# PSUM banks of the attention: four for maximum tiles and two for one-head score steps, in place of three shared pairs

**Trace summary.** One profiled execution on the slowest core, in us unless ns is written; L12 is line 12 of the kernel. 1 busy time (PEld: TensorE's weight loads), 2 busy tenths in 40 slices (PEclk: granted clock), 3 DMA queues, 4 the chain that ended last, 5 costly groups with the idle time before them and its releaser, 6 DMA issues. The chain is left out here.

```text
span 1828.7 us, 28220 instructions
## 1 busy us (share of the span) xinstructions
PE 1613.8 (88%) x10822; PEld 888.9 (49%) x10822; DVE 1314.2 (72%) x1832; ACT 948.5 (52%) x1354; POOL 618.1 (34%) x744
## 2 busy tenths in 40 slices
PE   4999948999999999975999999974899999999996
PEld 3888723334334333324788888861333433333332
DVE  6656467787777777715988888767777777777761
ACT  3555503666666666663444444420566566566564
POOL 1555501224224224241333333330132423423324
PEclk9999957999999999986999999986999999999998
DMA  3343285344534524013222221119442542533401
GB/s 107 128 140 117 99 154 74 84 59 88 102 46 94 106 37 105 2 42 122 86 70 70 70 68 61 59 41 139 87 69 36 127 73 42 134 61 53 89 2 47
DMA packets 118791, 145.89 MB, mean 80 GB/s; under 512 B 9728, under 2 KB 91776, under 8 KB 118400
## 3 DMA queue, kind: packets, MB, share of 16 engines
q1 hardware_dynamic: 118656, 144.09, 35.5%
HBM read 92.41 MB, written 50.86 MB: 78 GB/s over the span
## 5 line engine op out<-in xcount | busy, mean ns | idle before, releaser
L1117 DVE TENSOR_REDUCE a_max_in<-a_ps_ring 128x2 f32<-128x1024 f32 (+3 forms) x768 | 719.7, 951 | 222.5 <-PE a_ps_ring L1249 180.6
L1085 ACT ACTIVATE a_probs<-a_ps_ring 128x1024 f32<-128x1024 f32 (+3 forms) x768 | 609.1, 809 | 395.0 <-PE a_ps_ring L1227 393.1
L1227 PE MATMUL a_ps_ring<-a_q_stack,a_k_stack 99*128 99x512 bf16 (+3 forms) x1536 | 377.7, 329 | 40.3 <-DVE a_max_in L1117 29.2
L1245 PE MATMUL a_ps_ring<-a_k_stack,a_q_stack 96*128 96x512 bf16 (+3 forms) x1536 | 396.8, 343 | 5.0 <-DVE a_max_in L1117 3.9
L1004 POOL TENSOR_SCALAR_AFFINE_SELECT a_probs<-a_probs 128x512 f32<-128x512 f32 x256 | 162.6, 635 | 548.0 <-ACT a_probs L1085 547.9
L1266 PE MATMUL a_ps_pv<-a_probs,a_v 128*17 128x512 f32 (+3 forms) x3072 | 323.3, 492 | 12.6 <-POOL a_probs L1004 7.6
L697 PE MATMUL f_ps_up<-f_xT,f_up 128*128 128x512 f32 (+1 forms) x1152 | 290.1, 403 | 30.4 <-DVE f_hid L568 19.0
L1245 PEld LDWEIGHTS a_ps_ring<-a_k_stack,a_q_stack 96*128 96x128 bf16 x1536 | 116.5, 100 | 305.1 <-ACT a_probs L1085 144.8
L697 PEld LDWEIGHTS f_ps_up<-f_xT,f_up 128*128 128x128 f32 (+1 forms) x1152 | 213.5, 189 | 89.3 <-DVE f_hid L568 25.4
L422 POOL TENSOR_TENSOR f_hT<-f_hid,f_hT 128x512 fp32r<-128x512 f32 x112 | 163.8, 1480 | 220.8 <-ACT f_hT L478 220.8
L1227 PEld LDWEIGHTS a_ps_ring<-a_q_stack,a_k_stack 99*128 99x128 bf16 x1536 | 103.6, 97 | 173.5 <-DVE a_max_in L1117 126.0
(11 more groups left out here) (98 smaller groups left out, 1246.4 us busy)
## 6 DMA issues: line engine op xcount, KB each, us to landing
qk_parts<-f_parts SPq DMA_DIRECT2D x32, 768.0 KB, 5.9
a_q_stack<-qk_parts SPq DMA_DIRECT2D x192, 128.0 KB, 6.6
a_k_stack<-qk_parts SPq DMA_DIRECT2D x192, 128.0 KB, 7.1
values<-f_v_out SPq DMA_DIRECT2D x16, 544.0 KB, 4.3
a_v<-values SPq DMA_DIRECT2D x8, 1088.0 KB, 11.3
gate<-f_g_out SPq DMA_DIRECT2D x16, 512.0 KB, 3.0
a_g_in<-gate SPq DMA_DIRECT2D x32, 256.0 KB, 3.2
f_x_in<-in_x SPq DMA_DIRECT2D x8, 512.0 KB, 4.5
```

The source lines that it names most:

```text
L1085: nc.scalar.activation(probs[:, at:at + 2, 0:w], ps_ring[:, scores_ring(no), :, 0:w], ACT.Exp).then_inc(exp_done, 1)
L1117: nc.vector.tensor_reduce(max_in[:, gn % 2, piece, 2 * p:2 * p + 2, i], ps_ring[:, max_ring(no), :, 0:w], AX.X, ALU.max).then_inc(max_take ...
L1227: ins = nc.tensor.matmul(ps_ring[:, scores_ring(no), e, 0:w], k_stack[0:PRODUCTS + MAXROWS, head, j * P:(j + 1) * P], q_stack[0:PRODUCTS + ...
L1245: ins = nc.tensor.matmul(out[:, e, 0:w], q_stack[0:PRODUCTS, head, i * P:(i + 1) * P], k_stack[0:PRODUCTS, head, piece * BANK:piece * BANK ...
```

**Starting point.**

- median of 3 runs: 1826.95 us (1824.95 to 1829.57)
- the profiled execution: 1830.38 us, span 1828.7 us
- granted TensorE clock, mean: 0.951
- busy, share of span: PE 88%, DVE 72%, ACT 52%, POOL 34%
- DVE L1117 (row maxima), 768: 719.7 us busy, 222.5 idle before, 180.6 of it ended by L1249
- ACT L1085 (exponentials), 768: 609.1 us busy, 395.0 idle before, 393.1 of it ended by L1227
- PE L1227 (scores), 1536: 377.7 us, 40.3 idle before, 29.2 of it ended by DVE L1117
- PE L1245 (maximum tiles), 1536: 396.8 us, 5.0 idle before, 3.9 of it ended by DVE L1117

**Reference program.**

```python
scores = jnp.einsum('bhqd,bhkd->bhqk', q, k) * scale
causal = jnp.tril(jnp.ones((t, t), dtype=bool))
scores = jnp.where(causal, scores, jnp.finfo(scores.dtype).min)
attn = jax.nn.softmax(scores, axis=-1)
out = jnp.einsum('bhqk,bhkd->bhqd', attn, v)
```

**Modification.** The six banks of the ring become two pairs for maximum tiles, used in turn, and two single banks for scores, one per head of the slot. A score step's two products and its exponential are now signalled head by head, so there are two exponentials in a slot, each of one head; scores of a head wait for the exponential of the same head in the slot before, and a maximum tile for the reduction of the tile two before. Every other waiter on `exp_done` has its count doubled (in the loads of the stacks and in the mask too, left out below).

```diff
-RING = 3
+RING = 2
...
-    ps_ring = ps("ps_ring", [RING, 2])
+    ps_max = ps("ps_max", [RING, 2])
+    ps_exp = ps("ps_exp", [2])
...
-    def scores_ring(no):
-        return 2 * no % RING
-
-    def max_ring(no):
-        return (2 * (no - AHEAD) + 1) % RING
...
-            act.wait_ge(exp_full, no + 1)
             after(act, pv_done, step_no(b, g, s) + 1 - RP // HG)
-            nc.scalar.activation(probs[:, at:at + 2, 0:w], ps_ring[:, scores_ring(no), :, 0:w],
-                                 ACT.Exp).then_inc(exp_done, 1)
+            for e in range(2):
+                act.wait_ge(exp_full, 2 * no + e + 1)
+                nc.scalar.activation(probs[:, at + e, 0:w], ps_exp[:, e, 0:w], ACT.Exp).then_inc(exp_done, 1)
...
-            nc.vector.tensor_reduce(max_in[:, gn % 2, piece, 2 * p:2 * p + 2, i], ps_ring[:, max_ring(no), :, 0:w],
+            nc.vector.tensor_reduce(max_in[:, gn % 2, piece, 2 * p:2 * p + 2, i], ps_max[:, no % RING, :, 0:w],
                                     AX.X, ALU.max).then_inc(max_taken, 1)
...
-            before = no - 2 + AHEAD
-            if before < ALL:
-                pe.wait_ge(max_taken, before + 1)
-            else:
-                pe.wait_ge(exp_done, no - 2)
             for e in range(2):
                 head = g * HG + n % 2 * 2 + e
-                ins = nc.tensor.matmul(ps_ring[:, scores_ring(no), e, 0:w],
-                                       k_stack[0:PRODUCTS + MAXROWS, head, j * P:(j + 1) * P],
-                                       q_stack[0:PRODUCTS + MAXROWS, head, q0:q0 + w], start=True, stop=True)
-            ins.then_inc(exp_full, 1)
+                after(pe, exp_done, 2 * no + e - 1)
+                nc.tensor.matmul(ps_exp[:, e, 0:w], k_stack[0:PRODUCTS + MAXROWS, head, j * P:(j + 1) * P],
+                                 q_stack[0:PRODUCTS + MAXROWS, head, q0:q0 + w], start=True, stop=True).then_inc(exp_full, 1)
...
-            before = no - AHEAD - 1
-            if before >= 0:
-                pe.wait_ge(exp_done, before + 1)
-            elif no >= RING:
-                pe.wait_ge(max_taken, no - RING + 1)
-            out = ps_ring[:, max_ring(no)]
+            after(pe, max_taken, no - RING + 1)
+            out = ps_max[:, no % RING]
...
-                pe.wait_ge(exp_done, slot_no(b, g, 2 * s + 1) + 1)
+                pe.wait_ge(exp_done, 2 * slot_no(b, g, 2 * s + 1) + 2)
```

More of the change, by code:

```diff
@@ L928, in load_stack @@
             if b:
-                sp.wait_ge(exp_done, slot_no(b - 1, g, SLOTS - 1) + 1)
+                sp.wait_ge(exp_done, 2 * slot_no(b - 1, g, SLOTS - 1) + 2)
             heads = slice(g % 2 * HG, g % 2 * HG + HG)
@@ L1001, in mask @@
             at = s * HG % RP
-            pool.wait_ge(exp_done, slot_no(b, g, 2 * s + 1) + 1)
+            pool.wait_ge(exp_done, 2 * slot_no(b, g, 2 * s + 1) + 2)
             block_ = probs[:, at:at + HG, 0:P]
```

**Estimate beforehand.** No engine was taken as full; buffer waits set PE's pace. A pair's path of 2.85 us, less 0.05, gave 2.80 against 2.74, 23 us over 384 pairs; less some 8 us, about +15: 1842 us, range 1798 to 1884.

**Outcome.** Run time went up by 4.9%.

The changed kernel takes 1914.62 us (median of 5 runs, 1913.4 to 1916.73) against 1824.95 us for the kernel before on the same chip: 1.0486 times as long, 95% interval 1.0472 to 1.0501, about 90 us slower.

The account below looks back on a forecast made before the run.

Parts of the forecast that it names:

- the likeliest case: Whole kernel: the change makes it slower, chance 0.55, against faster 0.32 and within 0.3% 0.13.
- two burdens: Attention passes: scores lose a slot of lead, waiting for the same head's last exponential; doubled exponentials add 131 us ScalarE work.
- net 15: Whole program: about +15 us, from 23 us slower on the loop's path and some 8 us given back by PE.
- The path of a pair of slots: Attention loop, from one odd slot's second exponential to the next's: 2.85 us, against 2.74 before the change.
- overlap: Path of a pair: overlap of fill and release may return about 0.05 us, leaving 2.80 us.
- small products hidden in waits: PE's small products, partly hidden in its wait before even slots, give back some 8 us.
- The undiscounted sum: Path of a pair of slots before anything is taken off: 2.85 us.
- Three terms: Path of a pair: second head's scores 0.26 and weigh 0.89; maximum tile 0.32; next scores 0.16 plus 0.21 until ScalarE.
- one too long: Path of a pair: two exponentials in a row on ScalarE, 1.01 us.
- a wait that the prediction had taken off the path: Attention loop: VectorE's transposes were said to leave the path together with its reductions; no separate size given.
- The second burden: ScalarE: each exponential becomes two, with a fixed part of 0.17 us, 768 x 0.17 = 131 us more work.
- strongest case for faster: Loop without VectorE's coupling: a pair nears PE's own 2.5 to 2.65 us, time near 1785 us; faster has chance 0.32.

**Why the prediction was wrong.**

The direction was right (slower was the likeliest case), but the size was not: 1842 us with a range up to 1884 was forecast and 1914.62 us measured, 90 us over the kernel before and not 15.

The main cause of the measured outcome is the wait of a head's scores for the same head's exponential of the slot just before. With each slot's exponential split in two and nothing else changed, the kernel before took 1825.74 us; with this wait added it took 1916.45 us, as slow as the whole change. The prediction named this wait as one of two burdens. Its price was the step that failed, in the middle and at the end of a pass, and what it left out at the start of a pass adds to it.

- **The middle of a pass, 39 us where net 15 were forecast for everything.** The path of a pair of slots was added up as 2.85 us, and then 0.05 us was taken off for overlap and 8 us for small products hidden in waits. The trace shows neither: it has 2.857 us per pair in a 400 us stretch, against 2.740 before. The undiscounted sum was close partly by luck. Over the 140 pairs of that stretch, the starts and ends in the trace give, on average, 1.21 us from ScalarE's end to the start of the maximum tile (counted: 1.15), 0.35 from there to the next slot's first scores (0.32), 0.42 until ScalarE begins (0.37), and 0.87 for two exponentials in a row (1.01). Three terms were too short by 0.14 us together, and one too long by as much. Of the first, 0.05 us is a wait that the prediction had taken off the path: the weighing waits 7.0 us in these 400 us for VectorE's transposes (17.1 us in the whole program), and in the same stretch of the kernel before it never does.
- **The end of a pass, 26 us, forecast as nothing.** The sum took all 768 slots as alike. In the last 34 slots of each pass there are no maximum tiles; the kernel before gave the scores all three pairs there and took 63.8 us for both ends, the changed kernel leaves four banks idle and takes 89.6 us. With the scores turned through three pairs there, and nothing else changed, both ends take 62.9 us. One of the changed kernel's two ends also ran in part at the lower TensorE clock and took 5.7 us longer than the other (47.6 against 41.9 us), so about 6 of the 26 us go with the clock; the run with three pairs kept the full clock.
- **The start of a pass, 19 us, not looked at.** The first 34 maximum tiles had three pairs and now have two, while the score banks stand empty. With the empty banks lent to them, the start falls from 86.6 to 65.8 us.

The second burden, 131 us more of ScalarE work from the doubled exponentials, was put too large, and by itself it is no cause: split exponentials alone took 1825.74 us against 1825.98 (ratio 0.9997, 0.9983 to 1.001). No run has the wait without the split, so how much the two together cost more than the wait alone is open. Busy time rose by 47 us in that run and 64 us in the changed kernel, since two exponentials in a row overlap: two of 512 columns take 1.09 us and not 2 x 0.595. The Trainium skill, ScalarE: Activation LUTs, section What ACT_TABLE_LOAD costs, puts this overlap at about 93 ns; the trace agrees, with 2 x 0.595 - 1.09 = 0.10 us.

The prediction's strongest case for faster was that maximum tiles freed from the shared ring let the loop come near PE's own work. This gain was real but small: with the wait in place, banks of their own shorten the middle of both passes from 1023.2 to 1004.6 us. The two-deep ring of these banks costs as much at the start. So the exchange gave VectorE's side a lead it could use little, and took from ScalarE's side the lead that kept it fed.

**What to carry to other kernels.**

When PSUM banks are divided anew, count for each consumer how many items its producer may be ahead. Where one item is lost, write down the chain that this closes (here: exponential, second head's scores, weighing, maximum tile, next scores, exponential) and add it up from rows. Do this for each phase of the loop: banks reserved for one kind of item are idle where only the other kind is made, so a shared ring, or a lease of the idle banks at start and end, is worth real time. Splitting an operation of an engine that idles can cost nothing in itself (here 768 more exponentials, 0 us, while the scores kept their lead), and a path that was summed up from rows should keep its terms rather than be discounted by hand.

**What the hardware showed.**

- The end of the first pass ran partly at a lower TensorE clock in the changed kernel: a granted clock of 0.68 in 819 to 851 us, a mix of the levels 2.4 and 1.2 GHz. PE had been busy 12.78 of the 16 us before. In the second pass it was busy 12.82 of 16 us at the same place and the granted clock stayed at 1.00. The end took 47.6 us in the first and 41.9 us in the second pass, so the fall goes with 5.7 us. In the kernel before with split exponentials and the added wait it was the second pass's end that ran in part at the lower level (granted clock 0.83 and 0.72) and took 47.0 us, and the first, at 1.00, 41.6 us. With three pairs in the end PE was busy 15.10 of 16 us, and the clock stayed up in both passes. The Trainium skill, TensorE: Matmul & The Clock Gate, section A second HAM failure mode: psum-queue depth-cycling, tells of a kernel whose short idle times between groups of matmuls make the clock go back and forth; the trace agrees in the first pass's end, where the clock fell and came back (0.50 in 827 to 844 us, 1.00 in 848 to 851 us), and not in the second's.
- The start also ran at the lower level for longer: the granted clock of the changed kernel is 0.50 in 294 to 300 us and 1.00 from 306 us on. In both of its passes the first scores fell into the low stretch, and those of the kernel before only in the first pass (0.50 in 294 to 300 us, 1.00 in 1289 to 1295 us). Whether this is part of the 19 us was not measured; the kernel before took 34.0 and 33.6 us for its two starts, and the changed kernel 43.3 us for each.
